# Graph-attention softmax: the masked row maximum taken from PSUM in one VectorE pass, with a parametric relu on ScalarE and the shift on GpSimd

### What is the reference?

```python
x: (32, 256, 256) float32; adj: (256, 256) int32, sparse, with the diagonal
Wh = einsum(x, W); e_src = Wh . a_src; e_dst = Wh . a_dst
logits = e_src[:, :, None] + e_dst[:, None, :]
logits = where(logits >= 0, logits, NEG_SLOPE * logits)
logits = where(adj == 0, -inf, logits)
attn = softmax(logits, axis=-1)
out = einsum(attn, Wh)
```

### Which lines change?

The row broadcast in PSUM gets the mask added on VectorE, and the same pass reduces to the row maximum, without the column. ScalarE adds the column as a bias and applies the leaky slope with the function Prelu, one tile of 128x256 at a time. GpSimd computes the negated leaky value of column plus maximum, the shift of the exponential, in four operations on 128x2. The logit step is gone. The step times, hops, arrival times and priorities of the scheduler are all replaced by new numbers, so the order of steps changes on every engine.

```diff
...
-         "dst": ("P", 216), "edge": ("D", 800), "leak": ("A", 520), "logit": ("D", 680), "prob": ("A", 986),
+STEPS = {"stats": ("D", 990, 1075), "coef": ("G", 1300), "norm": ("A", 1000, 1093), "turn": ("P", 434, 600),
+         "dst": ("P", 218, 382), "edge": ("D", 695, 780), "leak": ("A", 800, 900), "shift": ("G", 1350, 1400),
+         "prob": ("A", 986, 1091), "pturn": ("P", 436, 601), "pvals": ("A", 478, 596), "rinv": ("D", 81, 162),
...
-HOP = {"PA": 220, "PD": 289, "PG": 224, "AD": 152, "AP": 262, "AG": 170, "DP": 256, "DA": 135, "DG": 155,
-       "GA": 75, "GD": 167}
+HOP = {"PA": 38, "PD": 39, "PG": 60, "AD": 32, "AP": 52, "AG": 60, "DP": 55, "DA": 34, "DG": 60,
+       "GA": 60, "GD": 60}
...
-ARRIVE_X = (3320, 6230, 6960, 13390)
+ARRIVE_X = (3150, 12600, 14600, 24000)
...
-FAVOUR = (0, 558512, -116344, -1212)
-URGENT = {"relu": 2010963, "norm": 1852180, "score": 1756731, "x0": 1587505, "pturn": 1271927, "smix": 972569,
+FAVOUR = (243417, 14757098, -21643905, -11380481)
+URGENT = {"ehi": 80327964, "ks": 80013549, "score": 58422668, "onorm": 57052348, "eturn": 56513867,
...
     def soften(g, *before):
         inner = 1 < g <= H1
         add(("dst", g), ("dst", g - 1) if inner else None, ("pvals", g - 2) if inner and g > 2 else None, *before)
-        add(("edge", g), ("dst", g), ("prob", g - 1) if inner else None)
-        add(("leak", g), ("edge", g))
-        add(("logit", g), ("leak", g))
-        add(("prob", g), ("logit", g), ("pturn", g - 1) if inner else None)
+        add(("edge", g), ("dst", g), ("leak", g - 1) if inner else None, ("shift", g - 1) if inner else None)
+        add(("leak", g), ("edge", g), ("prob", g - 1) if inner else None)
+        add(("shift", g), ("edge", g), ("prob", g - 1) if inner else None)
+        add(("prob", g), ("leak", g), ("shift", g), ("pturn", g - 1) if inner else None)
 
...
+                def shift(s, g):
+
+                    pool.wait_ge(edge_up[s], g + 1)
+                    h = g - 1 if 1 <= g <= H1 else 0
+                    pool.tensor_tensor(MX[s][:, :], MX[s][:, :], SD[s][:, :, h], ALU.add)
+                    pool.drain()
+                    pool.tensor_scalar(SH[s][:, 0, :], MX[s][:, :], 0.0, SLOPE[g] - 1.0, ALU.max, ALU.mult)
+                    pool.tensor_scalar(SH[s][:, 1, :], MX[s][:, :], -SLOPE[g], None, ALU.mult)
+                    pool.drain()
+                    if g:
+                        pool.wait_ge(prob_up[s], g)
+                    pool.tensor_tensor(NMX[s][:, :], SH[s][:, 0, :], SH[s][:, 1, :], ALU.add).then_inc(shift_up[s], 1)
+
...
                 def leak(s, g):
 
                     act.wait_ge(edge_up[s], g + 1)
-                    act.activation(LK[s][:, :, :], LG[s][:, :, :], ACT.Relu, scale=1.0 / SLOPE[g] - 1.0).then_inc(leak_up[s], 1)
+                    if g:
+                        act.wait_ge(prob_up[s], g)
+                    h = g - 1 if 1 <= g <= H1 else 0
+                    for t in range(T):
+                        ins = act.activation(LK[s][:, t, :], LG[s][:, t, :], ACT.Prelu, bias=SD[s][:, t, h:h + 1],
+                                             alpha=SLOPE[g])
+                    ins.then_inc(leak_up[s], 1)
 
                 def prob(s, g):
 
                     if 2 <= g <= H1:
                         act.wait_ge(pturned[s], g)
-                    act.wait_ge(logit_up[s], g + 1)
-                    for t in range(T):
-                        ins = act.activation(PR[s][:, t, :], LG[s][:, t, :], ACT.Exp,
-                                             bias=NMX[s][:, t:t + 1], scale=-1.0, accum_out=SUM[g % 2][s][:, t:t + 1])
+                    act.wait_ge(leak_up[s], g + 1)
+                    act.wait_ge(shift_up[s], g + 1)
+                    for t in range(T):
+                        ins = act.activation(PR[s][:, t, :], LK[s][:, t, :], ACT.Exp,
+                                             bias=NMX[s][:, t:t + 1], accum_out=SUM[g % 2][s][:, t:t + 1])
                     ins.then_inc(prob_up[s], 1)
 
...
                     dve.wait_ge(dst_up[s], g + 1)
                     if g:
-                        dve.wait_ge(prob_up[s], g)
-                    h = g - 1 if 1 <= g <= H1 else 0
-                    for t in range(T):
-                        ins = dve.scalar_tensor_tensor(LG[s][:, t, :], dst_bank(s, g)[:, 0:N], SD[s][:, t, h:h + 1],
-                                                       mask[:, t, :], ALU.add, ALU.add)
+                        dve.wait_ge(leak_up[s], g)
+                        dve.wait_ge(shift_up[s], g)
+                    for t in range(T):
+                        ins = dve.tensor_tensor_reduce(out=LG[s][:, t, :], in0=dst_bank(s, g)[:, 0:N], in1=mask[:, t, :],
+                                                       scale=1.0, scalar=-3.0e38, op0=ALU.add, op1=ALU.max,
+                                                       accum_out=MX[s][:, t:t + 1])
                     ins.then_inc(edge_up[s], 1)
-
-                def logit(s, g):
-
-                    dve.wait_ge(leak_up[s], g + 1)
-                    dve.sem_inc(reducing, 1)
-                    for t in range(T):
-                        ins = dve.tensor_tensor_reduce(out=LG[s][:, t, :], in0=LG[s][:, t, :], in1=LK[s][:, t, :],
-                                                       scale=-SLOPE[g], scalar=3.0e38, op0=ALU.add, op1=ALU.min,
-                                                       accum_out=NMX[s][:, t:t + 1])
-                    ins.then_inc(logit_up[s], 1)
 
```

More of the change, by code:

```diff
@@ L47 @@
 TURN = {LN0: 0, LN1: 1, LN2: 2, LN3: 3}
-STEPS = {"stats": ("D", 982), "coef": ("G", 1277), "norm": ("A", 986), "turn": ("P", 434), "hi": ("A", 478),
[12 rows of a table removed]
-LONG_STEPS = {("rinv", GATS): (666,), ("proj", 5): (5220,), ("vals", 0): (528,), ("vals", 5): (528,), ("rinv", 0): (314,),
-              ("expo", H1): (716,), ("elu", H1): (1548,), ("coef", LN2): (2651, 1277), ("coef", LN3): (2651, 1277)}
-HOP = {"PA": 220, "PD": 289, "PG": 224, "AD": 152, "AP": 262, "AG": 170, "DP": 256, "DA": 135, "DG": 155,
-       "GA": 75, "GD": 167}
+STEPS = {"stats": ("D", 990, 1075), "coef": ("G", 1300), "norm": ("A", 1000, 1093), "turn": ("P", 434, 600),
[15 rows of a table added]
+LONG_STEPS = {("rinv", GATS): (866, 751), ("proj", 5): (5900, 6053), ("vals", 0): (545, 658), ("vals", 5): (545, 658),
+              ("rinv", 0): (314, 540), ("expo", H1): (716, 833), ("elu", H1): (1560, 1647), ("coef", LN2): (2700, 1300),
+              ("coef", LN3): (2700, 1300)}
+HOP = {"PA": 38, "PD": 39, "PG": 60, "AD": 32, "AP": 52, "AG": 60, "DP": 55, "DA": 34, "DG": 60,
+       "GA": 60, "GD": 60}
 SETUP = -1
@@ L81 @@
 }
-SET_TIMES = {"adjf": 335, "dots0": 1597, "lo0": 675, "mask": 1631, "wlo": 602, "lo1": 1225, "dots1": 1880, "bias": 728,
-             "dots5": 1440, "cols5": 324, "bob": 335, "split0": 520, "whi": 478, "split1": 520, "split5": 520, "wturn": 434,
+SET_TIMES = {"adjf": 335, "dots0": 1640, "lo0": 675, "mask": 1720, "wlo": 650, "lo1": 1280, "dots1": 2300, "bias": 728,
+             "dots5": 1620, "cols5": 324, "bob": 335, "split0": 520, "whi": 478, "split1": 520, "split5": 520, "wturn": 434,
              "bvo": 861, "lo5": 1225}
-STEPS.update({name: (e, SET_TIMES[name]) for e in SET_STEPS for name, _ in SET_STEPS[e]})
@@ L87 @@
-ARRIVE = {"adjf": 4050, "split0": 4780, "dots0": 5510, "bob": 8180, "split1": 16300, "dots1": 19220, "split5": 22860,
-          "dots5": 22860, "bias": 26130}
-ARRIVE_TURN = (4050, 8180, 9020, 9750, 10480, 11930, 11930, 12660)
-ARRIVE_X = (3320, 6230, 6960, 13390)
-ISSUE = {"P": 2, "A": 0, "D": 0, "G": 0}
-FAVOUR = (0, 558512, -116344, -1212)
-URGENT = {"relu": 2010963, "norm": 1852180, "score": 1756731, "x0": 1587505, "pturn": 1271927, "smix": 972569,
[L97 to L110, removed]
+STEPS.update({name: (e, SET_TIMES[name], SET_TIMES[name] + 110) for e in SET_STEPS for name, _ in SET_STEPS[e]})
+ARRIVE = {"adjf": 3900, "split0": 11800, "dots0": 11800, "bob": 15000, "split1": 26900, "dots1": 29300, "split5": 34300,
+          "dots5": 34300, "bias": 40200, "gb": 40200}
@@ new lines @@
+ARRIVE_TURN = (3900, 15000, 15700, 16400, 17500, 19900, 19900, 21300)
+ARRIVE_X = (3150, 12600, 14600, 24000)
+ISSUE = {"P": 2, "A": 0, "D": 0, "G": 0}
+FAVOUR = (243417, 14757098, -21643905, -11380481)
+URGENT = {"ehi": 80327964, "ks": 80013549, "score": 58422668, "onorm": 57052348, "eturn": 56513867,
+          "eT": 55506604, "shift": 51746365, "elo": 41413504, "up": 41346177, "q": 40307070,
+          "k": 36005580, "leak": 35676445, "sd": 32655543, "x1": 31408313, "turn": 28464376,
+          "lo": 28360126, "spturn": 26190387, "elu": 24360774, "nbr": 23135930, "hi": 20972429,
+          "norm": 19894617, "oT": 16533555, "mhi": 14909821, "x0": 14666547, "mix": 14041720,
+          "pturn": 13298051, "ysum": 10955993, "vals": 10391750, "relu": 9057915, "x2": 3936258,
+          "oturn": 2799771, "down": 2542378, "self": 32963, "dst": -475280, "pnorm": -3952716,
```

(19 more changed lines are left out.)

### What does the profiler show before the change?

One profiled execution on the slowest core, in us unless ns is written; L12 is line 12 of the kernel. 1 busy time (PEld: TensorE's weight loads), 2 busy tenths in 40 slices (PEclk: granted clock), 3 DMA queues, 4 the chain that ended last, 5 costly groups with the idle time before them and its releaser, 6 DMA issues.

```text
span 281.8 us, 5321 instructions; the slowest of 8 cores (276.1 to 281.8 us)
## 1 busy us (share of the span) xinstructions
PE 246.4 (87%) x1729; PEld 212.4 (75%) x1729; DVE 200.8 (71%) x684; ACT 185.4 (66%) x484; POOL 86.7 (31%) x160
## 2 busy tenths in 40 slices
PE   1095888699999778999999997999989999999985
PEld 1084776488888567999889976998777998888763
DVE  1285699989999999998774587869677665445342
ACT  1264896454988878778734564466767767889850
POOL 3041149502024241222674456575333300000000
PEclk9999899889999999999999999999999999999999
DMA  5899830000000000000000000000000000010012
GB/s 134 184 247 337 177 79 0 1 3 0 0 0 3 0 0 3 1 0 2 0 0 2 1 0 2 1 0 2 1 3 0 2 0 2 2 40 2 0 40 74
DMA packets 8247, 9.52 MB, mean 34 GB/s; under 512 B 536, under 2 KB 7708, under 8 KB 8092
## 3 DMA queue, kind: packets, MB, share of 16 engines
q1 hardware_dynamic: 8220, 9.18, 12.2%
HBM read 8.13 MB, written 1.05 MB: 33 GB/s over the span
## 4 chain that ended last, share of the span: by engine, by line
PE 47%; DVE 19%; issue 8%; ACT 8%; DMA 4%; DVEq 4%; SPq 4%; POOL 4%; POOLq 1%; ACTq 0%
PE bankA L1145 8%; PE bankB L1332 7%; PE bankB L1145 7%; PE bankB L1230 6%; PE bankA L1350 4%; DMA X<-in_x 4%; DVE LG L944 4%; SPq L545 3%; DVE LG L935 3%; PE bankB L1370 3%; PE bankB L1243 2%; DVE EL L814 2%; PE bankA L1265 2%; ACT PR L727 2%; DVE PR L981 2%
## 5 line engine op out<-in xcount | busy, mean ns | idle before, releaser
L748 ACT ACTIVATE PT<-bankB 128x512 f32<-128x512 f32 x48 | 26.9, 596 | 12.8 <-PE bankB L1230 12.7
L646 POOL TENSOR_TENSOR QK<-EL,ER 128x256 fp32r<-128x256 f32 x24 | 19.6, 839 | 43.5 <-ACT ER L769 43.5
L1230 PE MATMUL bankB<-ident,PR 128*128 128x128 f32 x192 | 27.5, 278 | 3.9 <-ACT PR L727 1.9
L727 ACT ACTIVATE PR<-LG,NMX 128x256 f32<-128x256 f32 x48 | 23.9, 504 | 6.4 <-DVE NMX L944 6.4
L1230 PEld LDWEIGHTS bankB<-ident,PR 128*128 128x128 f32 x192 | 21.1, 141 | 7.8 <-ACT PR L727 2.4
L944 DVE CUSTOM_DVE_ANT_0 LG<-LG,LK 128x256 f32<-128x256 f32 x48 | 23.5, 532 | 1.0 <-ACT LK L719 0.8
L1332 PE MATMUL bankB<-QK 32*128 32x256 f32 x192 | 24.1, 293 | 0.1
L1332 PEld LDWEIGHTS bankB<-QK 32*128 32x128 f32 x192 | 20.1, 184 | 4.2 <-issue 3.5
L696 ACT ACTIVATE HN<-X,NMR,RS 128x256 f32<-128x256 f32 x32 | 17.5, 594 | 8.3 <-POOL NMR L615 8.1
L610 POOL TENSOR_TENSOR NM<-zero,MV 128x2 f32<-128x2 f32 x20 | 4.6, 231 | 56.4 <-DVE MV L904 56.4
L1083 DVE CUSTOM_DVE_ANT_0 LK<-bankB,mask 128x256 f32<-128x256 f32 x32 | 12.0, 422 | 10.7 <-PE bankB L1332 10.4
(11 more groups left out here) (225 smaller groups left out, 763.2 us busy)
## 6 DMA issues: line engine op xcount, KB each, us to landing
X<-in_x SPq DMA_DIRECT2D x4, 256.0 KB, 10.4
ET<-in_L_gnn_W_heads SPq DMA_DIRECT2D x4, 256.0 KB, 8.4
ET<-in_L_gnn_a_heads SPq DMA_DIRECT2D x1, 1024.0 KB, 12.9
ET<-in_L_gnn_W_out SPq DMA_DIRECT2D x1, 1024.0 KB, 13.4
out_dram<-ET SPq DMA_DIRECT2D x4, 256.0 KB, 2.2
VAL<-in_L_gnn_W SPq DMA_DIRECT2D x1, 512.0 KB, 9.6
LK<-in_adj SPq DMA_DIRECT2D x1, 256.0 KB, 2.9
VAL<-in_L_gnn_W SPq DMA_DIRECT2D x1, 256.0 KB, 4.2
```

What stands on the lines that cost most here:

```text
L646: ins = pool.tensor_tensor(EQ[s][:, c * H1 + e, :], EL[s][:, c, :], ER[s][:, e * K + c, :].bitcast(f32), ALU.subtract)
L727: ins = act.activation(PR[s][:, t, :], LG[s][:, t, :], ACT.Exp, bias=NMX[s][:, t:t + 1], scale=-1.0, accum_out=SUM[g % 2][s][:, t:t + 1])
L748: act.activation(PT[s][:, :, :], two(bank), ACT.Copy).then_inc(pvals_up[s], 1)
L1230: last = pe.transpose(bank[:, j * N + t * P:j * N + (t + 1) * P], PR[s][:, t, j * P:(j + 1) * P], ident[:, :])
```

### What were the times without the change?

| what | value |
|---|---|
| time, median of 3 runs | 284.08 us |
| span of the profiled execution, slowest core | 281.8 us (cores 276.1 to 281.8) |
| TensorE matmul busy | 246.4 us (87%) |
| VectorE busy | 200.8 us (71%) |
| ScalarE busy | 185.4 us (66%) |
| GpSimd busy | 86.7 us (31%) |
| share of the chain that ended last | TensorE 47%, VectorE 19%, ScalarE 8%, issue 8% |

### Faster or slower?

Change in run time: +1.9%.

The changed kernel took 289.43 us (median of 4 runs, 288.63 to 290.66), the kernel before 284.33 us (median of 4, 282.45 to 285.9) on the same chip. The ratio is 1.0188, with a 95% interval of 1.0124 to 1.0253: slower by about 2%, where 276 us had been forecast.

What follows compares the result with a forecast made beforehand. VectorE was taken to pace 42 to 112 us and TensorE 112 to 266 us, so relief returns only TensorE idle time: 7 us plus 1 us, 284 less 8 gives 276 us, 80% between 269 and 284 us.

Steps and rivals of the forecast that it cites:

- save about 24 us: VectorE: second pass (L944) removed, L935's replaced by a maximum-reducing pass; 48 us before, about 24 us for 48 new pieces.
- GpSimd's 22 us more: GpSimd, mostly idle before: four tiny operations a step at 231 ns each, about 22 us in all.
- ScalarE's 14 us more: ScalarE: 48 biased 128x256 pieces at most 594 ns, 28.5 us for L719's 14.9 us; busy 51.4 of 70 us there.
- The risk that was named: Shift waits in GpSimd's queue, ScalarE paces 42 to 112 us; badly fitting order loses 2 to 4 us, 288 us; slower 0.13.
- nothing for the new order: Whole kernel: the refitted step order was counted as neither gain nor loss, 0 us of the 8 us saving.
- 8 us of TensorE's idle time: TensorE: 7 us of its 8.3 us idle before 112 us returned, and 1 us of 3.3 us after it.

### Why was the prediction wrong?

**What was right.** VectorE was forecast to save about 24 us; it went from 200.8 to 177.8 us busy. GpSimd's 22 us more were 20, ScalarE's 14 us more were 6, since the 48 Prelu passes occupy 21.4 us (505 ns each, partly overlapping) and not 28.5. TensorE's idle time from 42 to 112 us was forecast to shrink by 7 us; on a core at full clock it went from 8.3 to 1.7 us. The risk that was named was waits behind GpSimd and a ScalarE that becomes the bottleneck, under an order that fits badly, ending at 288 us. The time came near that, but not by this path: the exponential waited 0.7 us in all for GpSimd's shift, and ScalarE was busy for 59.9 of 70 us from 42 to 112 us, TensorE for 68.3. ScalarE's normalization did wait longer for GpSimd, 15.2 us and not 8.1; with the new operations in the old order it waited 6.0 us (core 5), so that growth too came with the order.

**The step that failed: "nothing for the new order".** The forecast counted 8 us of TensorE's idle time as returned and put the replacement of the step order at nothing, without a reason; so it took TensorE's 246 us of work as fixed. With the new order that work took 250.6 to 254.2 us on six cores and 263.2 us on a core whose clock fell.

**The main cause is TensorE's clock on one or two of the eight cores.** In the changed kernel the last value projection of the fourth layer (12 matmuls of 128x256) is followed by three score steps (32 rows in use) and a narrow head product. Behind these the granted clock falls to 0.50 on some cores, the lower of the two levels (1.2 GHz), and stays there for 23.9 us, with TensorE busy all the time. Such a core ends at 286 to 289 us, the others at 275.5 to 281 us, and the metric is the slowest core. It struck 10 of 64 cores, in 7 of 8 executions; the eighth took 280.37 us, less than the 284.2 us of the kernel before. One moved step shows what the falls cost: with that projection moved behind the three scores and the head product, everything else equal, the kernel took 282.8 us against 289.54 us on the same chip, and one core in 120 fell, in two comparisons. The Trainium skill, on the page "TensorE: Matmul & The Clock Gate", section "Part 1: The HAM clock gate (the "warmup" mystery)", says that the low clock is the default and activity lifts it. The two levels agree with this trace; but TensorE was busy without a break for 23.9 us before the clock rose, so on the second point page and measurement differ, and the measurement decides. The same page's section "HAM oscillation — how this bites in real kernels" tells of falls in waits for data of some microseconds between bursts of matmuls; here TensorE had idled for 0.48 us, so this fall is not the one described there.

**The second cause holds on the cores without a long fall.** They gained 1.6 us (277.05 against 278.65 us, medians in the two profiles) and 2.5 us on the second chip (276.6 against 279.15 us, medians of the cores with a mean clock of 0.98 or more), where 8 were forecast. On a core at full clock idle time fell by 8.6 us, as forecast, and busy time rose by 6.1 us. TensorE's busy time rose from 244.5 to 246.8 us over the cores to 250.6 to 254.2 us, because the new order breaks up groups of like steps: one score step alone occupies 0.97 us, each further one behind it 0.35 us, and there are 27 groups of them, not 20. With the new operations in the old order busy time was 245.5 to 248.4 us, and the scores occupied 24.1 us and not 28.3. So that growth is the order's.

**Neither is the operations' fault.** With the new operations in the old order the kernel took 283.04 us where the kernel before took 287.4 us (ratio 0.9893, interval 0.9814 to 0.9972). Part of that distance is the clock as well: the kernel before had 11 of 56 cores with a mean clock below 0.98 on that chip, this one none of 32. For cores above 0.98 the medians are 278.55 us with the new operations and 279.1 us before, 0.55 us apart. The old order left TensorE idle for 5.6 us from 42 to 112 us, so the new operations needed another order to be worth more, and this one paid for its early gain in the fourth layer.

**What stays open.** What exactly sets the fall off isn't settled, nor why only some cores are struck, nor why one core was back at full clock in less than 4 us and others after 23.9. The idle gap is not it by itself, as a core of the kernel with the moved step idled 0.83 us just ahead of the scores and kept its clock. Nor is the stretch of steps by itself: with the old operations in the new order (306.56 us) all eight profiled cores ran the same TensorE steps at the same spacing, 0.48 us gap included, 22 to 30 us later, and none of 32 cores showed the long fall. A regrouped TensorE order, with the other engines' orders left alone, took 291.27 us with clock dips on 25 of 32 cores, so the gain from regrouping could not be measured.

### What carries over to other kernels?

Relief of a pacing engine is worth at most the idle time of the next one, and only if the new order leaves that engine's own work as short: count how often its steps change kind, and price a step alone and behind one of its kind from the timeline. Where the metric is the slowest of several cores, look at each core's clock before explaining a median: here a clock fall near the end cost some 10 us on one core in six, and moving one step of TensorE's order took that away. A change and its refitted schedule are two changes; running each with the other's counterpart shows which one moved the time.

### What did the runs show of the hardware?

- TensorE can sit at a granted clock of 0.50 for 23.9 us while it is busy without a break. In the last stage of this kernel that cost 8 to 12 us on a core (medians of 277.85 and 276.6 us for the others in the two comparisons, 286.2 to 288.8 us for those).
- The same TensorE steps with the same spacing can pass at full clock: on five other cores of the same execution, and on all eight cores with the old operations in the new order. Another core of that execution fell at the same step and was back in less than 4 us.
- Which core falls changes from one execution to the next: 3 and 7, then 6, then 7, then 2 and 7 in the first four executions.
- Six score matmuls (32 rows, 256 columns) that follow six others of another graph add 0.35 us to TensorE's timeline, against 0.97 us for a lone step, at the same 293 ns of mean duration: busy sums of equal work can differ by 4 us in 24.
- On ScalarE, Prelu with a bias column takes 505 ns for 128x256, the normalization with a bias and a scale column 598 ns, each in the changed kernel.
